# Coupling network: two batches per bank in layers two and three, a row-tiled last layer, the factor's multiply-add on ScalarE

### Which function is being tuned?

```python
gf = sigmoid(gelu(gelu(mean(x) @ gw1 + gb1) @ gw2 + gb2) @ gw3 + gb3)   # one value per batch
out = x                                                                  # [4, 512, 128]
for _ in range(3):
    h = gelu(out @ w1 + b1)       # 128 -> 128
    h = gelu(h @ w2 + b2)         # 128 -> 64
    h = gelu(h @ w3 + b3)         # 64 -> 32
    tf = sigmoid(h @ w4 + b4)     # 32 -> 1
    coupling = 0.1 + adaptive_range * (0.7 * gf + 0.3 * tf - 0.5) * 2.0
    out = out + coupling * twist(out)     # twist: a signed permutation of the features
x = layernorm(x + out)
```

### What was edited?

Layer two of two batches goes into one bank, one batch in partitions 0 to 63 and one in 64 to 127, each by a matmul with 64 weight columns; one evacuation takes both. Layer three of such a pair is one matmul over 128 rows (its weights stand twice on the diagonal) with 64 result rows, and its evacuation covers 64 partitions. The last layer takes 32 rows for each batch, in row tiles of the array at partitions 32 x batch, into banks 0 and 1; cn4 holds its weights at all four row offsets. The factor's multiply-add moves from VectorE to ScalarE, as an Identity activation in place. The twists get four banks of their own. The four batches run as two pairs, one behind the other, in all three cycles, and the transposes back of all batches stand behind the last cycle on TensorE. Eight small loads of weights and biases are added.

```diff
+def coupling_order(c):
+    if c == 0:
+        return ["in0", "in1", "in2", "last", "mid0", "in3", "gn0", "low0", "mid1", "gn1", "tw0", "tw1", "gn2", "th0", "low1", "tw2", "tw3", "th1"]
+    return ["in0", "in1", "tw0", "in2", "mid0", "in3", "low0", "mid1", "tw1", "th0", "low1", "tw2", "tw3", "th1"]
...
+            def narrow(c, pair):
+                rows = slice(64 * pair, 64 * pair + 64)
+                n = LA["low", c, pair]
+                act.wait_ge(a_full, n + 1)
+                act.activation(H3[rows, :], bank_a(n)[rows, :], ACT.Gelu, bias=cnb[rows, 2:3]).then_inc(a_free, 1)
+            def factors(c, b):
+                n = B * c + b
+                act.wait_ge(th_full, n + 1)
+                if c:
+                    act.wait_ge(state_ready, n - B + 1)
+                act.activation(TH[:, b, :], PS[:, b % 2, :], ACT.Tanh, scale=0.5, bias=cbias[:, 0:1]).then_inc(th_free, 1)
+                act.wait_ge(cb_ready, 1)
+                act.wait_ge(th_free, n + 1)
+                act.activation(TH[:, b, :], TH[:, b, :], ACT.Identity, scale=cA[:, 0:1], bias=cB[:, b:b + 1]).then_inc(th_ready, 1)
...
-                    dve.wait_ge(a_free, LA["cn", c, 3, b] + 1)
-                    link(dve.tensor_scalar(CP[:, b, :], TH[:, b, :], cA[:], cB[:, b:b + 1], ALU.mult, ALU.add))
-                    n = LV["twist", c, b]
-                    dve.wait_ge(v_full, n + 1)
-                    dve.tensor_tensor(CP[:, b, :], CP[:, b, :], bank_v(n), ALU.mult).then_inc(v_free, 1)
-                    dve.wait_ge(v_free, n + 1)
+                    dve.wait_ge(tw_full, B * c + b + 1)
+                    dve.wait_ge(th_ready, B * c + b + 1)
+                    link(dve.tensor_tensor(CP[:, b, :], TH[:, b, :], bank_w(b), ALU.mult))
                     dve.tensor_tensor(FS[:, b, :], FS[:, b, :], CP[:, b, :], ALU.add).then_inc(state_ready, 1)
...
+            def first_layer(c, b):
+                if c:
+                    pe.wait_ge(state_ready, B * (c - 1) + b + 1)
+                else:
+                    pe.wait_ge(a_free, LA["xT", "F", b] + 1)
+                lane_a(("in", c, b), lambda bank: mm(bank, cn1[:], FS[:, b, :]))
+            def second_layer(c, pair):
+                pe.wait_ge(a_free, LA["in", c, 2 * pair + 1] + 1)
+                def emit(bank):
+                    mm(bank[0:64, :], cn2[:, 0:64], H1[:, 2 * pair, :])
+                    return mm(bank[64:P, :], cn2[:, 0:64], H1[:, 2 * pair + 1, :])
+                lane_a(("mid", c, pair), emit)
+            def third_layer(c, pair):
+                pe.wait_ge(a_free, LA["mid", c, pair] + 1)
+                rows = slice(64 * pair, 64 * pair + 64)
+                lane_a(("low", c, pair), lambda bank: mm(bank[rows, :], cn3[:, 0:64], H2[:, pair, :]))
+            def last_layer(c, pair):
+                pe.wait_ge(a_free, LA["low", c, pair] + 1)
+                if c or pair:
+                    pe.wait_ge(th_free, B * c + 2 * pair)
+                for b in (2 * pair, 2 * pair + 1):
+                    rows = slice(32 * b, 32 * b + 32)
+                    mm(PS[:, b % 2, :], cn4[rows, :], H3[rows, :]).then_inc(th_full, 1)
...
-                    lane_a(("cn", c, layer, b), lambda bank: mm(bank, w[:], src[:, b, :]))
-                    if layer == 3:
-                        lane_v(("twist", c, b), lambda bank: mm(bank, twist[:], FS[:, b, :]))
...
+                    mm(bank_w(int(i)), twist[:], FS[:, int(i), :]).then_inc(tw_full, 1)
...
-                if c == CYCLES - 1 and group[0] == 2 and layer < 2:
-                    back(layer)
+            for b in range(B - 2):
+                back(b)
```

More of the change, by code:

```diff
@@ L118 @@
 D_INPUT, D_QKV, D_SUMS, D_NORMED = 1, 2, 3, 11
-LAST_INPUT = (0, 0, B - 1)
-def coupling_groups(c):
-    return [range(B)] if c < CYCLES - 1 else [range(2), range(2, B)]
+def coupling_order(c):
+    if c == 0:
+        return ["in0", "in1", "in2", "last", "mid0", "in3", "gn0", "low0", "mid1", "gn1", "tw0", "tw1", "gn2", "th0", "low1", "tw2", "tw3", "th1"]
+    return ["in0", "in1", "tw0", "in2", "mid0", "in3", "low0", "mid1", "tw1", "th0", "low1", "tw2", "tw3", "th1"]
 def early_batch(e_all, after):
@@ L148, in lane_a_tasks @@
     for c in range(CYCLES):
[L149 to L156, removed]
+        for step in coupling_order(c):
+            kind, n = step[:-1], step[-1]
+            if step == "last":
+                t += [("xT", "F", B - 1)]
+            elif kind == "gn":
+                t += [("gn", int(n))]
+            elif kind in ("in", "mid", "low"):
+                t += [(kind, c, int(n))]
     return {key: n for n, key in enumerate(t)}
@@ L175, in lane_v_tasks @@
     t += [("kv", 0), ("kv", 1)] + [("oD", 0, h) for h in range(2)]
[L176 to L181, removed]
+    t += [("back", b) for b in range(B)]
     return {key: n for n, key in enumerate(t)}
@@ L312, in decoder @@
         cnb, gnb = sb("cnb", [P, 4]), sb("gnb", [P, 3])
-        w4col = sb("w4col", [32, 2])
+        w4col = sb("w4col", [P, 2])
         ar1 = sb("ar1", [P, 1])
@@ L408, in decoder @@
         H2 = BIG[:, 2048:4096].rearrange("p (b n) -> p b n", b=B)
-        H3 = BIG[:, 4096:6144].rearrange("p (b n) -> p b n", b=B)
+        H3 = BIG[:, 4096:4608]
         TH = REG[:, 0:2048].rearrange("p (b n) -> p b n", b=B)
@@ L419, in bank_v, with bank_w @@
             return PS[:, 6 + n % 2, :]
+        def bank_w(b):
+            return PS[:, (6, 7, 2, 3)[b], :]
         x_in = [sem(f"x_in{b}") for b in range(B)]
@@ L434, in decoder @@
         vbd_zero = sem("vbd_zero")
+        th_full, th_free, th_ready, tw_full, cb_ready = (sem(n) for n in ("th_full", "th_free", "th_ready", "tw_full", "cb_ready"))
         s0_ready, s0_sub, p0_ready = (sem(n) for n in ("s0_ready", "s0_sub", "p0_ready"))
@@ L446, in decoder @@
         block = es.enter_context(nc.Block())
-        N_W0, N_MOE, N_QKV, N_PERC, N_CN = 16 * 8, 16 * 6, 16 * 2, 16 * 10, 16 * 15
+        N_W0, N_MOE, N_QKV, N_PERC, N_CN = 16 * 8, 16 * 6, 16 * 2, 16 * 10, 16 * 23
         WIDE = ([(wq1s[:, 512 * n:512 * n + 512], WQHI[:, 512 * n:512 * n + 512], WQLO[:, 512 * n:512 * n + 512]) for n in range(2)]
@@ L488, in _ @@
             sp.wait_ge(consts, N_CONST)
+            sp.dma_start(cn3[64:P, 32:64], cw3).then_inc(cn_in, 16)
+            for i in range(B):
+                if i:
+                    sp.dma_start(w4col[32 * i:32 * i + 32, 0:1], cw4).then_inc(cn_in, 16)
+                    sp.dma_start(cnb[32 * i:32 * i + 32, 2:3], cb3_.rearrange("(p a) -> p a", a=1)).then_inc(cn_in, 16)
+            sp.dma_start(cnb[64:P, 1:2], cb2_.rearrange("(p a) -> p a", a=1)).then_inc(cn_in, 16)
             for dst, src in ((cn1, cw1), (cn2, cw2), (cn3, cw3), (gn1, gw1), (gn2, gw2)):
                 sp.dma_start(dst[0:src.shape[0], 0:src.shape[1]], src).then_inc(cn_in, 16)
-            sp.dma_start(w4col[:, 0:1], cw4).then_inc(cn_in, 16)
-            sp.dma_start(w4col[:, 1:2], gw3).then_inc(cn_in, 16)
+            sp.dma_start(w4col[0:32, 0:1], cw4).then_inc(cn_in, 16)
+            sp.dma_start(w4col[0:32, 1:2], gw3).then_inc(cn_in, 16)
             for n, src in enumerate((cb1_, cb2_, cb3_)):
@@ L561, in last_layers @@
                 pool.wait_ge(cn_in, N_CN)
-                settled(pool.tensor_copy(cn4[0:32, :], w4col[:, 0:1].broadcast_to([32, P])))
-                settled(pool.tensor_copy(gn3[:], w4col[:, 1:2].broadcast_to([32, P])))
+                settled(pool.tensor_copy(cn4[:], w4col[:, 0:1].broadcast_to([P, P])))
+                settled(pool.tensor_copy(gn3[:], w4col[0:32, 1:2].broadcast_to([32, P])))
             def rstd(key):
@@ L952, in _ @@
                              (gth[:], P, ACT.Tanh, 0.5, cbias[:, 1:2]))
[L953 to L964, removed]
-                        act.wait_ge(coef_ready, 1)
-                    gdst, rows, func, scale, bias = global_layers[layer]
-                    evac(("gn", layer), gdst, rows=rows, cols=B, func=func, scale=scale, bias=bias)
+            def narrow(c, pair):
[3 more added lines that the diff above has]
+                act.activation(H3[rows, :], bank_a(n)[rows, :], ACT.Gelu, bias=cnb[rows, 2:3]).then_inc(a_free, 1)
@@ new lines, in _ @@
+            for c, step in [(c, step) for c in range(CYCLES) for step in coupling_order(c)]:
+                kind, i = step[:-1], step[-1]
+                if step == "last":
+                    evac(("xT", "F", B - 1), FS[:, B - 1, :])
+                elif kind == "in":
+                    evac(("in", c, int(i)), H1[:, int(i), :], func=ACT.Gelu, bias=cnb[:, 0:1])
+                elif kind == "mid":
+                    evac(("mid", c, int(i)), H2[:, int(i), :], func=ACT.Gelu, bias=cnb[:, 1:2])
+                elif kind == "low":
+                    narrow(c, int(i))
+                elif kind == "gn":
+                    if int(i) == 2:
+                        act.wait_ge(coef_ready, 1)
+                    gdst, rows, func, scale, bias = global_layers[int(i)]
```

(39 more changed lines are left out.)

### What does the profiler show before the change?

One profiled execution on the slowest core, in us unless ns is written; L12 is line 12 of the kernel. 1 busy time (PEld: TensorE's weight loads), 2 busy tenths in 40 slices (PEclk: granted clock), 3 DMA queues, 4 the chain that ended last, 5 costly groups with the idle time before them and its releaser, 6 DMA issues.

```text
span 1120.9 us, 18232 instructions
## 1 busy us (share of the span) xinstructions
PE 1043.4 (93%) x6794; PEld 888.2 (79%) x6794; DVE 738.5 (66%) x1736; ACT 503.5 (45%) x933; POOL 248.6 (22%) x308
## 2 busy tenths in 40 slices
PE   6859889999997599999999999999999999999896
PEld 3647678888886478998999999899999899999432
DVE  5867867556566668777767667657676756762257
ACT  4336554333235554544434444435444435443453
POOL 7111400053735222212121111112111111110001
PEclk9969999999999689999999999999999999999998
DMA  7100000000001000000000000000000000000001
GB/s 234 7 1 1 1 1 1 1 1 1 1 1 38 1 1 2 1 2 1 1 2 1 1 1 2 1 2 2 1 2 1 2 1 1 2 1 1 1 1 38
DMA packets 15682, 10.13 MB, mean 9 GB/s; under 512 B 8759, under 2 KB 14827, under 8 KB 15083
## 3 DMA queue, kind: packets, MB, share of 16 engines
q1 hardware_dynamic: 15595, 8.96, 2.8%
HBM read 7.60 MB, written 1.05 MB: 8 GB/s over the span
## 4 chain that ended last, share of the span: by engine, by line
PE 81%; DVE 9%; ACT 4%; POOL 3%; issue 2%; DMA 1%; POOLq 0%; DVEq 0%; ACTq 0%; SPq 0%
PE PS L1458 77%; PE PS L1470 2%; POOL VXA L639 2%; PE PS L1829 1%; DVE BIG L1077 1%; DVE mx L1074 1%; DVE st L983 1%; DVE KB L1287 1%; DVE X_ODD L994 1%; ACT BIG L727 1%; DVE X_EVEN L994 1%; POOL rs L570 0%; ACT XT L727 0%; ACT BIG L757 0%; DMA QB<-crow 0%
## 5 line engine op out<-in xcount | busy, mean ns | idle before, releaser
L1458 PEld LDWEIGHTS PS<-VXA,BIG 128*128 128x128 f32 (+1 forms) x3136 | 400.7, 192 | 26.7
L1458 PE MATMUL PS<-VXA,BIG 128*128 128x65 f32 (+2 forms) x3136 | 395.8, 271 | 0.0
L941 ACT ACTIVATE BIG<-PS 128x512 f32<-128x512 f32 (+1 forms) x320 | 189.8, 593 | 228.9 <-PE PS L1458 228.2
L1343 DVE TENSOR_REDUCE mxm<-PS 128x1 f32<-128x512 f32 x256 | 170.7, 688 | 83.6 <-PE PS L1458 78.7
L1458 PE MATMUL PS<-QA,KA 128*128 128x512 f32 (+1 forms) x320 | 145.4, 454 | 0.3
L1458 PE MATMUL PS<-QB,KB 128*128 128x512 f32 (+1 forms) x320 | 126.1, 394 | 0.0
L1458 PE MATMUL PS<-KA,QA 128*128 128x512 f32 (+1 forms) x512 | 116.2, 330 | 0.7 <-DVE mxm L1343 0.5
L1458 PEld LDWEIGHTS PS<-KA,QA 128*128 128x128 f32 x512 | 87.0, 190 | 21.4 <-DVE mxm L1343 2.3
L673 POOL CAST KA<-KA 64x78 fp32r<-64x78 f32 (+1 forms) x128 | 54.9, 429 | 221.5 <-ACT KA L914 218.0
L914 ACT ACTIVATE KA<-PS,b1s 64x78 fp32r<-64x78 f32 (+1 forms) x128 | 64.3, 502 | 84.5 <-PE PS L1458 82.9
L673 POOL CAST QB<-QA 64x512 fp32r<-64x512 f32 x64 | 39.0, 609 | 257.2 <-ACT QA L914 257.0
(11 more groups left out here) (255 smaller groups left out, 1536.3 us busy)
## 6 DMA issues: line engine op xcount, KB each, us to landing
X_EVEN<-in_x SPq DMA_DIRECT2D x4, 256.0 KB, 3.8
VXA<-in_L_ffn_Wg SPq DMA_DIRECT2D x1, 1024.0 KB, 5.8
VXA<-in_L_ffn_Wu SPq DMA_DIRECT2D x1, 1024.0 KB, 7.7
VXA<-in_L_ffn_Wd SPq DMA_DIRECT2D x1, 1024.0 KB, 9.4
REG<-in_L_xattn_Wkv SPq DMA_DIRECT2D x1, 1024.0 KB, 4.8
QB<-crow SPq DMA_DIRECT2D x64, 2.0 KB
out<-X_EVEN SPq DMA_DIRECT2D x4, 256.0 KB, 2.3
wq1s<-in_L_xattn_Wq SPq DMA_DIRECT2D x1, 512.0 KB, 8.3
```

The costliest lines, as they stand in the source:

```text
L941: act.activation(PX[0:rows, g % 4, :], PS[0:rows, g % 2, :], ACT.Exp, scale=SCALE_W).then_inc(pw_ready, 1)
L1343: dve.tensor_reduce(mxm[:, p % 2, h, m:m + 1], PS[:, 2 + g % 2, :], AX.X, ALU.max).then_inc(mu_free, 1)
L1458: return pe.matmul(dst, lhsT, rhs, start=start, stop=stop, **kw)
```

### How long did it take before?

| what | value |
| --- | --- |
| median of three runs | 1122.23 us |
| the profiled execution: time, span | 1122.65 us, 1120.9 us |
| mean granted TensorE clock | 0.977 |
| TensorE matmul busy (PE) | 1043.4 us, 93% |
| VectorE busy (DVE) | 738.5 us, 66% |
| ScalarE busy (ACT) | 503.5 us, 45% |
| GpSimd busy (POOL) | 248.6 us, 22% |
| first matmul of the coupling network | at 1046.00 us |
| last addition to its state ends | at 1110.65 us |

### Faster or slower?

About level: a run takes 0.45% less time than it did.

The kernel takes 1117.47 us after the change (median of seven runs, 1116.08 to 1118.91), against 1120.76 us before (seven runs, 1119.28 to 1124.82). The ratio is 0.9955, with a 95% interval of 0.9941 to 0.9968: 0.45% faster, 5.0 us by the ratio. The profiled execution of after took 1118.83 us, with a span of 1117.1 us. That is 3.8 us less span than before, and stages are compared on these two traces.

The account below looks back on a forecast made before the run. TensorE bounds the old cycle but is no longer the only limit after the change. Some 8 to 9 us saved over three cycles, less 2 to 4 us in the tail, net about 5.8 us: 1116.5 us, range 1111.5 to 1120.5.

Parts of the forecast that it names:

- 8 to 9 us over three cycles: Coupling network: about 3 us less per cycle, some 8 to 9 us over its three cycles.
- TensorE bounds the old cycle: Steady cycle before the change: TensorE is the bound, busy 18.69 of 18.70 us, against ScalarE's 10.97 and VectorE's 7.49.
- Row and column tiles overlap, and TensorE alone would allow 13 to 15 us: Last layer's tile pairs cost near one matmul, layer two's may overlap likewise; by TensorE alone a cycle could be 13-15 us.
- The count of 20, then 16, then 14 matmuls: Matmuls per cycle: 20 before, 18 with layer three halved, 16 with last-layer overlap, 14 if layer two overlaps too.
- A period of 15 to 16 us: Network cycle after the change, walked through in order with traced durations: 15 to 16 us, about 3 us less.
- A factor on ScalarE was counted as 1.3 us: ScalarE's in-order stretch of four factors, 1.3 us each, delays the first layers of the next cycle.
- the walk: Walking through the cycle's order with durations from the trace, which gave the period of 15 to 16 us.
- The first cycle gains less than the others: First of the three network cycles: gains less, as it starts on a norm; no size given.
- Two to four us given back at the end: Tail: 2 to 4 us lost, from transposes leaving the third cycle and batches 0 and 1's norms preceding the last updates.
- The rival, reloads of ScalarE's table by Identity: Factor stretches: Identity between Tanh and Gelu reloads the table, 1.28 us each, 15 us, near 1131 us; slower given 0.05.

### Why the prediction held, and which of its steps failed

The forecast was 1116.5 us, from a cycle of 15 to 16 us and 2 to 4 us given back at the end. The measured change, 0.45% faster, is in the direction and of the size that was forecast; 1117.47 us lies inside the range of 1111.5 to 1120.5 us, in the class "within 0.5%" that was given 0.43 and not in the likelier "faster by over 0.5%" (0.52). The net is right, but not every part of it is. The forecast added up 8 to 9 us over three cycles less 2 to 4 us at the end. On the traces it was 7.7 us (2.47, 2.61, and 2.61 for a third cycle at the steady pace) less 4.0 us, and a halved clock in the first cycle hid another 1.5 us.

**Main cause.** Before, TensorE alone set the cycle (18.65 us for 20 matmuls). The change cuts and overlaps its matmuls and takes the period to 16.04 us. That is the sum of a gain and a loss. With the factor's multiply-add put back on VectorE, TensorE again filled the period and it was 14.03 us (the kernel took 1114.46 us against 1123.09 us, a ratio of 0.9917): the new layout and order are worth 4.6 us a cycle, and the Identity on ScalarE takes 2.0 us of them back. Of the gain, the column tiles of layer two are the largest piece that a run isolates. With its two matmuls of a pair one behind the other, the period was 17.40 us and the kernel took 0.9985 of the time before instead of 0.9955. The rest, layer three halved, the last layer's row tiles, the twists' own banks and the pairs' offset, wasn't separated.

**TensorE bounds the old cycle: right.** It was busy for 18.69 of 18.70 us. The kernel before with only the multiply-add moved to ScalarE took 1123.0 us against 1123.09 us: 0.81 us more work behind each Tanh, and no effect (ratio 0.9997, 0.9985 to 1.0010).

**Row and column tiles overlap, and TensorE alone would allow 13 to 15 us: right, though not every tile pays.** Four records of row tiles took 1.13 us and four of column tiles 1.08 us, where a single full matmul of two records takes 1.10 us. The page "TensorEngine Tiling (Array Packing)" of the Trainium skill (Key Properties) says that different tiles can run their weight loads and matmuls in parallel, and that a change of tiling mode drains the engine; this trace agrees with the first, and with the second as far as each change costs 0.15 to 0.20 us here (starts 1.01 to 1.06 us apart instead of 0.86 us). The count of 20, then 16, then 14 matmuls gave 13 to 15 us, and TensorE is busy for 14.04 us a cycle. The prediction said that the cycle wouldn't get all of it; what it didn't tell is which overlap pays. With the last layer's two matmuls one behind the other the period stayed at 16.04 us; only the tail became 0.90 us longer. ScalarE asks for the second result 1.5 us after the first, so its coming 0.86 us later is hidden. Layer two stands in the stretch that TensorE does set (7.27 us), and there the overlap of both pairs is worth 1.36 us a cycle.

**A period of 15 to 16 us: at the upper edge, with two terms too small.** It measures 16.04 us. A factor on ScalarE was counted as 1.3 us. It measures 1.50 us from Tanh to Tanh, as the Identity takes 0.81 us; two stretches with two factors each make that 0.8 us a cycle. The profile of the kernel before already had the price of such an instruction, as the only one of this size with a scale and a bias for each partition (here from PSUM) shows beside a plain copy (line, engine, operation, count, busy us, mean ns):

```profile
L727 ACT ACTIVATE XT<-PS 128x512 f32<-128x512 f32 x28 | 16.2, 593 | 35.5 <-PE PS L1470 35.4
L727 ACT ACTIVATE XT<-PS,lnw 128x512 f32<-128x512 f32 x1 | 0.8, 777 | 3.3 <-PE PS L1470 3.3
```

The changes of tile shape weren't named at all: five in the 7.27 us stretch, some 0.9 us. Both together are 1.7 us, and the period is still only at the edge, so other terms of the walk were too long; which ones stays open.

**The first cycle gains less than the others: wrong.** Cut at the last addition to the state, it gained 2.47 us in the profiled run against 2.61 us for the second, but a halved clock took 1.5 us of that. With the last two updates ahead of the norms, which leaves the first cycle as it is, the profiled run had the full clock there: the cycle took 22.58 us from its first matmul (1047.96 us) to its last addition, 4.07 us less than the 26.65 us before. What of the change makes it gain more than the second wasn't separated. The last additions of the cycles, before, after, and in that run:

```profile
1072.65 0.69 DVE L1437 TENSOR_TENSOR XT<-XT,REG 128x512 f32<-128x512 f32 x1
...
1091.30 0.69 DVE L1437 TENSOR_TENSOR XT<-XT,REG 128x512 f32<-128x512 f32 x1
...
1109.96 0.69 DVE L1437 TENSOR_TENSOR XT<-XT,REG 128x512 f32<-128x512 f32 x1
```

```profile
1070.09 0.69 DVE L1460 TENSOR_TENSOR XT<-XT,REG 128x512 f32<-128x512 f32 x1
...
1086.13 0.69 DVE L1460 TENSOR_TENSOR XT<-XT,REG 128x512 f32<-128x512 f32 x1
...
1106.17 0.69 DVE L1460 TENSOR_TENSOR XT<-XT,REG 128x512 f32<-128x512 f32 x1
```

```profile
1070.54 0.69 DVE L1457 TENSOR_TENSOR XT<-XT,REG 128x512 f32<-128x512 f32 x1
```

**Two to four us given back at the end: right at its upper edge, with half of the reason wrong.** The third cycle took 20.04 us between last additions where the second took 16.04 us: 4.0 us given back. The prediction named two reasons: the transposes of batches 0 and 1 no longer run inside the third cycle, and VectorE does their residual and norm ahead of the last two updates. The second one fails. With that order reversed, the last update ended 4.0 us earlier, but the kernel 1.3 us later on the trace. What lies on the path is VectorE's whole remaining work, in whatever order. The timeline of the kernel after:

```profile
1098.17 1.09 PE L1493 MATMUL PS<-ident,XT 128*128 128x128 f32 x8
...
1098.86 0.69 DVE L1446 TENSOR_TENSOR Y<-PS,X_ODD 128x512 f32<-128x512 f32 x1 [0.99 <-PE PS L1493]
...
1104.12 0.69 DVE L1459 TENSOR_TENSOR REG<-REG,PS 128x512 f32<-128x512 f32 x1
```

From 1098.86 us VectorE is busy for 14.92 of the last 18.24 us, and the first 5.26 us (to 1104.12 us) are the residual and statistics of batches 0 and 1 and a norm's output. Before, that work ran between 1100.98 and 1106.38 us beside the last pair's matmuls, and only 14.15 us of tail stood behind the last pair's first Tanh (its factor starts at 1106.75 us). The timeline of the kernel before:

```profile
1100.98 0.69 DVE L1420 TENSOR_TENSOR Y<-PS,X_ODD 128x512 f32<-128x512 f32 x1
...
1105.27 1.11 DVE L994 TENSOR_SCALAR X_EVEN<-Y,mv,rs 128x128 f32<-128x128 f32 x4
```

That starting it earlier would bring the time back has not been shown: the one run that tried, with pair 0 ahead in the third cycle, had its clock halved for 3.6 us and came out at the same ratio as the change, 0.9952 against 0.9955.

**The rival, reloads of ScalarE's table by Identity: didn't happen.** The only load in the network is the one at its start, as before, in the kernel after and in the old order with the Identity alike:

```profile
1047.02 1.28 ACT L731 ACT_TABLE_LOAD   x1 [7.46 <-PE PS L1481]
```

### What carries over to other kernels?

When an engine sets a stage and its work is cut, split the new period by the chain of waits before counting the cut work in full: overlapping the two matmuls of each pair was worth 1.36 us a cycle in the layer where TensorE was on the chain and nothing in the layer where ScalarE's work hid it. Work moved to a less busy engine is free only as long as the old bound stands; here the same Identity cost nothing in the old order and 2.0 us a period in the new one. In a tail, count the work left on the engine that ends it, and check what used to run beside something else. When pieces of work are offset against each other, cut the stages at more than one instruction: the first cycle's gain read 4.45 us by its first matmul and 2.47 us by its last addition.

### What did the runs show of the hardware that was not expected?

An Identity of 128 x 512 float32 from SBUF with a scale and a bias for each partition takes ScalarE 0.81 us, more than a Tanh or Gelu of the same size from PSUM (0.69 us) and than VectorE's multiply-add (0.55 us). In the kernel before, instructions of this size from PSUM took 0.59 us as a copy without such operands, 0.68 us as an Identity with a bias for each partition, and 0.78 us as an Identity with a scale and a bias for each: the time followed these operands and not the function.

TensorE's clock can differ between two executions over the same instructions. Between 1046.00 and 1051.37 us the engine was busy for 3.57 of 5.37 us, with two gaps of 1.35 and 0.45 us among them, and in the profiled run of the kernel after the clock then was 0.50 (1.2 GHz), as its windows view shows:

```profile
1046.00:1051.37 5.37, 3.57 (x11) 1.21 (x9) 3.96 (x16) 3.23 (x4) 1.01 (x1) 0.98 0.00 0
1051.37:1053.28 1.91, 1.91 (x5) 0.30 (x5) 1.64 (x3) 0.60 (x1) 0.00 (x0) 0.50 0.00 0
1053.28:1055.00 1.72, 1.72 (x5) 0.56 (x4) 0.00 (x0) 0.69 (x1) 0.00 (x0) 0.64 0.00 0
```

Layer two of pair 0 took 1.98 us there and 1.08 us in later cycles, and the next matmul 1.73 instead of 1.12 us: 1.5 us in all. With the multiply-add back on VectorE, which leaves this place as it is, the profiled run was busy for 3.57 of 5.37 us as well, and its clock behind it was 1.00:

```profile
1049.97:1053.00 3.03, 2.37 (x10) 0.74 (x10) 1.73 (x3) 2.12 (x4) 0.00 (x0) 1.00 0.00 0
```

So 1.5 us of any difference between two single traces here can be the clock. The page "TensorE: Matmul & The Clock Gate" of the Trainium skill (Part 1) says that how many matmuls of one kernel run at the lower clock while it warms up is run-variable; these traces show such a difference between runs for a fall of the clock in the middle of a kernel.
